# A block mask in the merged attention stage: added on TensorE as a second accumulated product, in place of a VectorE multiply

**Profiler page.** One profiled execution on the slowest core, in us unless ns is written; L12 is line 12 of the kernel. 1 busy time (PEld: TensorE's weight loads), 2 busy tenths in 40 slices (PEclk: granted clock), 3 DMA queues, 4 the chain that ended last, 5 costly groups with the idle time before them and its releaser, 6 DMA issues. The chain is left out here.

```text
span 2101.6 us, 29461 instructions
## 1 busy us (share of the span) xinstructions
PE 1928.2 (92%) x10300; PEld 1613.6 (77%) x10300; DVE 1039.0 (49%) x1659; ACT 749.7 (36%) x1128; POOL 1076.1 (51%) x807
## 2 busy tenths in 40 slices
PE   6999999999999999979999799998789875899997
PEld 5888788877897788857777699996677763678885
DVE  2547654765565655663341233334677764782111
ACT  3326333633345333622122112223333444443332
POOL 5765477547844775443227846523354323843332
PEclk9999999999999999989999899998999986999998
DMA  4231332224221322243217655423966555430000
GB/s 146 101 110 34 133 105 90 71 76 134 92 95 66 122 99 100 102 172 120 105 59 265 195 169 173 144 71 116 289 155 181 152 156 165 156 110 31 20 20 20
DMA packets 172236, 248.11 MB, mean 118 GB/s; under 512 B 44944, under 2 KB 69520, under 8 KB 172112
## 3 DMA queue, kind: packets, MB, share of 16 engines
q1 hardware_dynamic: 157024, 202.09, 30.7%
q0 software_dynamic: 9472, 34.09, 4.8%
q10 hardware_dynamic: 5616, 10.23, 1.3%
HBM read 179.77 MB, written 66.58 MB: 117 GB/s over the span
## 5 line engine op out<-in xcount | busy, mean ns | idle before, releaser
L255 POOL TENSOR_TENSOR a_w_hl<-a_w_raw,a_w_hl 128x2048 fp32r<-128x2048 f32 x63 | 290.7, 4615 | 150.8 <-ACT a_w_hl L320 150.8
L436 PE MATMUL a_proj<-a_c_hl,a_w_hl 128*128 128x512 f32 x768 | 183.0, 398 | 21.4 <-DVE a_w_hl L556 19.9
L436 PEld LDWEIGHTS a_proj<-a_c_hl,a_w_hl 128*128 128x128 f32 x768 | 146.1, 192 | 53.4 <-issue 20.3
L510 PE MATMUL a_proj<-a_w_hl,a_a_hl 128*128 128x512 f32 x768 | 179.5, 392 | 4.0 <-DVE a_a_hl L612 4.0
L436 PE MATMUL a_proj<-a_w_hl,a_c_hl 128*128 128x512 f32 x768 | 181.2, 392 | 0.0
L436 PE MATMUL a_proj<-a_a_hl,a_w_hl 128*128 128x512 f32 x768 | 176.4, 390 | 0.0
L320 ACT ACTIVATE a_w_hl<-a_w_raw 128x2048 fp32r<-128x2048 f32 x64 | 122.4, 1912 | 151.1 <-PE a_proj L436 106.7
L339 ACT ACTIVATE a_sq<-a_proj,a_vecs 128x512 f32<-128x512 f32 x128 | 88.0, 690 | 230.9 <-PE a_proj L436 153.4
L510 PEld LDWEIGHTS a_proj<-a_w_hl,a_a_hl 128*128 128x128 f32 x768 | 142.7, 188 | 34.3 <-POOL a_w_hl L255 5.5
L436 PEld LDWEIGHTS a_proj<-a_a_hl,a_w_hl 128*128 128x128 f32 x768 | 143.6, 188 | 29.7
L279 POOL TENSOR_TENSOR a_ssum<-a_ssum,a_sq 128x512 f32<-128x512 f32 x112 | 145.4, 1298 | 37.1 <-ACT a_sq L339 32.4
(11 more groups left out here) (254 smaller groups left out, 3522.7 us busy)
## 6 DMA issues: line engine op xcount, KB each, us to landing
a_w_raw<-in_a_ki_w SPq DMA_DIRECT2D x16, 1024.0 KB, 5.0
a_w_raw<-in_a_vi_w SPq DMA_DIRECT2D x16, 1024.0 KB, 4.9
a_w_raw<-in_a_q_w SPq DMA_DIRECT2D x16, 1024.0 KB, 4.9
a_w_raw<-in_a_o_w SPq DMA_DIRECT2D x16, 1024.0 KB, 5.3
spare<-in_b_gate_up POOLq DMA_DIRECT2D x32, 352.0 KB, 3.8
l_sorted_rows<-b_zeros SPq DMA_DIRECT2D x39, 256.0 KB, 3.2
spare<-l_sorted_rows SPq DMA_DIRECT2D x39, 256.0 KB, 3.2
l_expert_out<-spare ACTq DMA_DIRECT2D x39, 256.0 KB, 3.5
```

The lines of the kernel that those rows point to most:

```text
L255: pool.tensor_tensor(w_hl[:, s, 1], w_raw[:, s], f32(w_hl[:, s, 0]), ALU.subtract)\
L436: mm = pe.matmul(proj[:, j, :], left, right, start=(k == 0 and n == 0), stop=(k == KC - 1 and n == 2))
L510: mm = pe.matmul(proj[:, j, :], a_hl[:, ap, k, j * P:(j + 1) * P], w_hl[:, i % 2, wp, k], start=(n == 0 and m == 0), stop=(n == 4 * G - 1 ...
```

**Starting point.**

| | before |
|---|---|
| median of 3 runs | 2105.95 us (2105.8 to 2112.45) |
| the profiled execution's own time | 2103.36 us |
| its span | 2101.6 us |
| PE busy | 1928.2 us (92%) |
| DVE busy | 1039.0 us (49%) |
| ACT busy | 749.7 us (36%) |
| POOL busy | 1076.1 us (51%) |

**Computes.**

```python
B, S, D, H = (4, 1024, 512, 16)
HD = D // H                                     # 32
bs, sl, nf = q.shape                            # 2048 tokens in all, 512 wide
Q = (q @ Wq.T + bq).reshape(bs, sl, H, HD)
K = (k @ Wk.T + bk).reshape(bs, sl, H, HD)
V = (v @ Wv.T + bv).reshape(bs, sl, H, HD)
score = jnp.einsum('bshd,bsgd->bshg', Q, K)     # 16 x 16 for each token
weight = jax.nn.softmax(score, axis=-1)
attn = jnp.einsum('bshg,bsgd->bshd', weight, V).reshape(bs, sl, nf)
return attn @ Wo.T + bo
```

**Modification.** The score products stay open (`stop=False`), and behind each of them a product of two constants is accumulated on the same row group. `same_tok` has, in each group of 32 rows, the mask's first 8 rows and zeros in the others; `not_tok` is 0 where row and column have the same token and -1e30 elsewhere. Their product is therefore 0 at a row's own columns and -1e30 at the others. VectorE drops the mask product and its buffer, and takes the maximum over each group of 8 columns straight from PSUM. TensorE's wait ahead of the next pair's scores is now for that reduction (`s_gathered`).

```diff
+    BIG = 1e30
...
-        masked_sc = sb("masked_sc", [P, UN, P])
+        same_tok = sb("same_tok", [P, P])
+        not_tok = sb("not_tok", [P, P])
+        low_row = sb("low_row", [P, 1], I32)
+        low_flag = sb("low_flag", [P, 1])
...
-            pool.wait_ge(const_made, 3)
+            pool.iota(low_row[:], pattern=[[0, 1]], base=0, channel_multiplier=1).then_inc(const_made, 1)
+            pool.wait_ge(const_made, 4)
...
-            pe.wait_ge(const_made, 4)
+            pe.wait_ge(const_made, 5)
+            pe.wait_ge(masked, 7)
...
                 if p:
-                    pe.wait_ge(s_masked, 2 * p)
+                    pe.wait_ge(s_gathered, 2 * p)
                 for y in range(UN):
                     for u in (2 * w, 2 * w + 1):
                         rows = slice(u % NQ * HD, (u % NQ + 1) * HD)
                         n = u // NQ * UN + y
                         mm = pe.matmul(sc_ps[:, u % 2, y, :], q_laid[rows, b % 2, n],
-                                       k_sb[rows, b % 2, :, n * TOK:(n + 1) * TOK], start=True, stop=True)
+                                       k_sb[rows, b % 2, :, n * TOK:(n + 1) * TOK], start=True, stop=False)
+                    for u in (2 * w, 2 * w + 1):
+                        rows = slice(u % NQ * HD, (u % NQ + 1) * HD)
+                        mm = pe.matmul(sc_ps[:, u % 2, y, :], same_tok[rows, :], not_tok[rows, :],
+                                       start=False, stop=True)
                 mm.then_inc(s_ready, 1)
...
                 p = u // 2
                 dve.wait_ge(s_ready, p + 1)
-                if u:
-                    dve.wait_ge(s_gathered, u)
-                dve.tensor_tensor(masked_sc[:], sc_ps[:, u % 2],
-                                  mask[:].rearrange("p h t -> p (h t)").unsqueeze(1).to_broadcast([P, UN, P]), ALU.mult)\
-                    .then_inc(s_masked, 1)
                 if p >= 3:
                     dve.wait_ge(p_ready, 2 * (p - 3) + 2)
-                dve.wait_ge(s_masked, u + 1)
-                dve.tensor_reduce(own_sc[:, p % 3, u % 2], masked_sc[:].rearrange("p y (g t) -> p y g t", t=TOK),
-                                  AX.X, ALU.add).then_inc(s_gathered, 1)
+                dve.tensor_reduce(own_sc[:, p % 3, u % 2], sc_ps[:, u % 2].rearrange("p y (g t) -> p y g t", t=TOK),
+                                  AX.X, ALU.max).then_inc(s_gathered, 1)
...
-            dve.wait_ge(const_made, 3)
+            dve.wait_ge(const_made, 4)
...
-            dve.wait_ge(masked, 3)
+            dve.tensor_scalar(low_row[:], low_row[:], HD - TOK, None, ALU.bitwise_and).then_inc(masked, 1)
+            dve.wait_ge(masked, 4)
+            dve.tensor_scalar(low_flag[:], low_row[:], 0.0, None, ALU.is_equal).then_inc(masked, 1)
+            dve.wait_ge(masked, 5)
+            as_rows = mask[:].rearrange("p h t -> p (h t)")
+            dve.tensor_scalar(same_tok[:], as_rows, low_flag[:], None, ALU.mult).then_inc(masked, 1)
+            dve.tensor_scalar(not_tok[:], as_rows, 1.0, BIG, ALU.subtract, ALU.mult).then_inc(masked, 1)
```

More of the change, by code:

```diff
@@ L1650, in l1_attention @@
         s_ready = sem("s_ready")
-        s_masked = sem("s_masked")
         s_gathered = sem("s_gathered")
```

**Estimate beforehand.** TensorE was taken to bound pairs 0 to 21, the loop through VectorE the last pairs. About 22 us, +2 us and under 1 us for constants gave +24, shaded to +23: 2129 us, range 2116 to 2143.

**After the run.** New time over old: 1.0081, so slower.

The changed kernel took 2125.32 us (median of 8 runs, 2116.58 to 2137.63) against 2108.38 us (median of 8 runs) for the kernel before: a ratio of 1.0081, 95% interval 1.005 to 1.0112, some 17 us slower. The profiled execution took 2129.39 us, its span is 2127.6 us.

What follows compares the result with a forecast made beforehand.

Steps and rivals of the forecast that it cites:

- TensorE bounds pairs 0 to 21, VectorE's saving is off the path there: Merged stage, pairs with projection items: TensorE busy 57.48 of 60 us, VectorE has slack, so its saving doesn't count.
- About 1.1 us for eight products: Each of 32 pairs: eight added products cost TensorE about 1.1 us, so 24 us over pairs 0 to 21.
- Four additions vanish in TensorE's waits for GpSimd's low part and for the moved queries: Two additions vanish in 5.7 us waits, those of pairs 22 and 23 in an 8.29 us wait; about 22 us remain.
- In the last pairs the loop through VectorE becomes 4.7 us against 4.48, 2 us lost: Last eight pairs: scores 2.25, maximum 0.7, normalising 0.85, maximum 0.7, hand-overs 0.2 make 4.7 us; +2 us in all.
- The sum: Whole kernel: +24 us, shaded to +23 because small idle gaps in the first regime may soak up a little.
- under 1 us: Ahead of the first projection item: the extra constants cost under 1 us.
- The way to the other side: VectorE's relief counts fully in ten pairs (14 us), added products hide almost everywhere: about 2097 us; chance of faster 0.04.

**Why the prediction was right, and where a term was off.**

**The main cause.** The kernel is about 17 us slower (2125.32 us against 2108.38) because each of the 22 pairs that have projection work carries eight more products on TensorE, the engine that bounds there: 0.9 us a pair, 19.5 us in all (204.0 us against 184.5 in the profiles). With these products added alone, VectorE's work left as it was, the first 22 pairs took 203.7 us, and the kernel 1.0111 times as long. With VectorE's saving alone they took 184.2 us. With the change made only in the ten pairs that have no projection work, the kernel took 1.0002 times as long (interval 0.999 to 1.0013).

**"TensorE bounds pairs 0 to 21, VectorE's saving is off the path there": right.** With VectorE's saving alone the spacing stayed at 6.28 to 6.32 us and pairs 0 to 22 took 184.2 us against 184.5. The kernel took 0.9966 times as long, some 6 us less; 2.5 us of that show in the last ten pairs of the profiles, and where the rest lies isn't shown.

**"About 1.1 us for eight products": the right mechanism, a size too high.** It measured 0.90. The prediction took the whole step from the scores' first product to the next item, 1.09 us, as the price of eight products. About 0.2 us of that is a fixed part paid once for each run of products; products added in the same run cost 0.11 us each. Running the mask product twice made a pair's scores 2.95 us, after 2.05 with one and 1.16 with none, equal steps of 0.9. So the 24 us for 22 pairs should have been 20.

**"Four additions vanish in TensorE's waits for GpSimd's low part and for the moved queries": right, and partly given back.** The wait for the moved queries shrank from 8.29 to 6.63 us, and pairs 22 and 23 cost nothing (14.9 us against 15.6). The waits for GpSimd's low part shrank from 5.7 to 3.9 us, more than the 1.1 us foreseen. But one pair later TensorE is idle for 2.04 us (2.05 in the changed kernel), and behind that it is granted the lower of its two clock levels, 1.2 GHz, for part of the pair. The longer scores now reach into that part: their later products follow at 0.43 us for two and not at 0.22. The windows of the same pair (pair 8 to 9) of before, then rows of its scores and its windows in the changed kernel (a windows line gives length, busy times, and the granted clock third from the end):

```profile
1584.30:1592.30 8.00, 7.93 (x56) 6.77 (x56) 5.54 (x11) 2.11 (x4) 2.91 (x3) 0.79 0.78 228
```

```profile
1596.85 0.49 PE L2112 MATMUL p_scores<-p_k,carry 32*128 32x128 f32 x4 [2.05 <-issue]
...
1597.99 0.70 PE L2112 MATMUL p_scores<-p_k,carry 32*128 32x128 f32 x4
1598.41 0.70 PE L2116 MATMUL p_scores<-p_not_tok,p_same_tok 32*128 32x128 f32 x4
```

```profile
1596.80:1607.30 10.50, 10.45 (x74) 9.06 (x74) 3.91 (x9) 1.99 (x4) 2.16 (x2) 0.67 0.61 192
```

That pair grew by 2.5 us (10.41 against 7.94), not 0.9, and so did the one that answers to it in the next block. Net, pairs 0 to 21 paid 19.5 us, 22 times 0.89.

**"In the last pairs the loop through VectorE becomes 4.7 us against 4.48, 2 us lost": wrong, in its sign too.** The loop is the one that was named: TensorE's scores, a maximum, the normalising, a maximum, and the next scores wait for it. With TensorE granted 1.00 it measured 4.21 us. The prediction added up durations and hand-overs. The steps from start to start are shorter: 2.10 us from the first score product to the first maximum (2.25 plus a hand-over was charged), 0.61 us from that to the normalising, 0.76 to the second maximum, 0.74 to the next scores. A VectorE instruction of 0.69 us is followed by the next after 0.61. Both sides of the trade show in this spacing: with VectorE's saving alone it was 3.32 us, 1.16 less than before, and each run of added products puts 0.89 us on top (4.21 with one, 5.10 with two). What the last eight pairs gained in all is less certain. Three profiles of the changed kernel have 32.5, 33.1 and 37.0 us for them, where the one of before has 34.9; in the third, TensorE was granted 0.50 for 16.0 us behind its wait for the moved queries. Of the 2.4 us in the first profile the five spacings in the middle give 1.3. The first spacing grew by 1.1 us at the lower clock (6.83 against 5.75), and the last shrank by 2.2 (4.65 against 6.90). There TensorE waited for ScalarE, 2.01 us before and 0.52 us in the changed kernel:

```profile
1747.09 1.94 PE L2116 MATMUL p_turned<-p_ident,p_probs 128*128 128x128 f32 x8 [2.01 <-ACT p_probs L1995]
```

```profile
1772.13 1.11 PE L2125 MATMUL p_turned<-p_ident,p_probs 128*128 128x128 f32 x8 [0.52 <-ACT p_probs L1999]
```

So the shorter loop is shown, and the sum over the eight pairs rests in part on that wait and on the clock.

**The sum.** The forecast was +24, shaded to +23; the terms of the first profile are +19.5, -0.7, -2.4 and +0.6 for the constants ("under 1 us" was right), +17. The range held the time with the direction right. The 6 us too much are chiefly the 0.2 us in each of the first 22 pairs and the last eight pairs. The forecast time of 2129 us lies nearer, 3.7 us off, by luck: it was built on a median before of 2105.95 us, which came to 2108.38 with more executions. The size of the step is known only to its interval, 1.005 to 1.0112, some 11 to 24 us, so the agreement of the four terms with 17 us to a tenth says little.

**The way to the other side** had the added products hide in overlap and idle gaps and VectorE's relief count in full. The relief does count, about 6 us where it is alone. The products don't hide: taking two row groups by turns does make a product cheap, but the 0.11 us already hold that. With the row groups taken one after the other a product costs 0.22 us and the scores of a pair 3.49 us, against 2.05 by turns. Each row group has a PSUM buffer of its own in this kernel, so it isn't shown apart from that. The Trainium skill, "TensorE: Matmul & The Clock Gate", section "Part 3: Packing small matmuls", says that matmuls placed on different row groups of the array can run at the same time. The traces agree with that rule, 0.11 against 0.22 us a product.

**The reduction from PSUM** costs what the one from SBUF did, 0.68 us against 0.69. The Trainium skill, "VectorE: DVE Perf Modes", section "The perf-mode tier table", gives `tensor_reduce` the same 1x rate from SBUF and from PSUM. The traces agree with that rule. What VectorE saved is the mask product, 0.68 us twice a pair.

**What stays open.** The stretch from the stage's first projection product to its first scores took 67.4, 67.4 and 68.0 us in three profiles of the changed kernel, at a granted clock of 0.85, and 62.9 us at 0.91 in the one profile of before. The work there is the same. With the row groups in sequence it was 67.9 us; with VectorE's saving alone 64.8, with the added products alone 64.8, with the change in the last ten pairs only 65.8, with the mask product twice 62.5. The last has all of the change's constants, so these alone don't explain it, but a stretch that came out long in every profile of the change is not shown to be chance. If those 4.5 us belong to the change, its terms come to 21.5 us, which the interval allows too, and the 21.0 us between the second profile's span (2122.6 us) and that of before agrees with it. The 19.5 us of the first 22 pairs stand either way.

**What to carry to other kernels.**

A nearly equal exchange of busy time between two engines (35.2 us onto TensorE, 38.2 us off VectorE) is not an even trade: price each side in the stretch where it acts, by whether its engine has idle time there. Work moved onto the engine that is back to back costs its full time, and the relief of the other engine is worth something only in the stretch where its wait ends last. Take the price of one more instruction in a run from the spacing inside the run, not from the whole run's length over its count, and take a loop's period from starts, not from a sum of durations.

**What the hardware showed that was not expected.**

- Eight float32 products of 32 rows on two row groups by turns follow at 0.11 us each, on one row group at 0.22 us: ordering the loop by row group cost the kernel some 65 us (2190.72 us against 2125.76). The PSUM buffer took turns with the row group.
- A TensorE that is busy all the time can still be granted a lower clock. With the row groups in sequence it was granted 0.83 over 31.0 us in which it was busy for 31.0 us, and 0.58 over 45.0 us, busy for all of them, in the last pairs; with the groups by turns, in pairs like the first of these, 1.00. The order isn't needed for it: in the third profile of the changed kernel TensorE was busy for 15.97 of 16.0 us behind the wait for the moved queries and was granted 0.50. Of the 65 us, 32 pairs times 1.44 us, 46 us, are the longer scores; the other 19 us are more than they explain, and in the 31.0 us unchanged work ran in part at the lower level, 1.2 GHz (two transposes of probabilities took 1.92 us there, 1.04 us in the changed kernel).
- How long TensorE stays at the lower level behind the same wait differs from one execution to the next of the same kernel. From the scores of pair 24 to those of pair 31 the changed kernel was granted 0.91, 0.90 and 0.79 in its three profiles, before 0.79 in its one. Windows that begin 4.1 and 1.3 us behind the start of pair 24's scores, of before and of the changed kernel's first profile:

```profile
1720.00:1750.00 30.00, 23.45 (x250) 18.76 (x248) 26.27 (x58) 14.79 (x40) 14.07 (x14) 0.84 0.55 152
```

```profile
1743.00:1770.00 27.00, 26.35 (x335) 22.76 (x335) 15.46 (x42) 12.98 (x34) 11.80 (x11) 0.91 0.50 136
```

TensorE ran more densely in the second, 26.35 of 27.0 us busy against 23.45 of 30.0. As the windows begin at different points, they don't compare the clock pair by pair.
